# Transformer tower on one core: outputs signalled by bank, low parts made in the root's pause, half of the query products started after three turned tiles

### What does this kernel compute?

```python
# layer 0: Fourier attention, then a plain MLP, 256 -> 1024 -> 256
x = x + attn
x2 = layer_norm(x, ln2_g, ln2_b)
x = x + (relu(x2 @ w1 + b1) @ w2 + b2)
...
# layer 1: 8 experts, 256 -> 1024 -> 256, computed for all tokens, each weighted by a gate
y = sum(gate[:, e:e+1] * (relu(n @ W1[e] + b1[e]) @ W2[e] + b2[e]) for e in range(8))
...
# layer 2: 8 experts with three matrices, 256 -> 256 -> 256 -> 256
y = sum(gate[:, e:e+1] * (relu(relu(n @ w1[e] + b1[e]) @ w2[e] + b2[e]) @ w3[e] + b3[e]) for e in range(8))
```

### What was edited?

It does four things. (1) In the last unit of each of the three blocks, TensorE signals `last_outputs` after the second and the fourth tile, and VectorE's additions wait for the bank that they read rather than for all five tiles. (2) VectorE's first three subtractions that make low parts of matrices, before between the norm and the splitting of `XT`, are divided: the first is issued behind the norm's aggregates, ahead of the wait for the square root, the other two between the third and fourth tile of the splitting. (3) The fillers between turning and the first products go from 6, 6 and 8 to 3, 3 and 5. (4) In all four layers the first half of the first query products waits for three turned tiles instead of five. The same edit of `add` as below is made in the `L2f_` block, where the signal comes in the second of two passes over the tiles.

```diff
             last.then_inc(var_done, 1)
+            if meanwhile:
+                meanwhile()
             v.wait_ge(sd_done, norm_nth(s) + 1)
...
-        def split_vector(v, s):
+        def split_vector(v, s, between):
 
             for g in range(NT):
+                if g == FIRST_HALF:
+                    between()
                 x = tile(g)
                 v.wait_ge(xt_done, xt_count(s, g + 1))
...
             pe.wait_ge(in_attn[layer % 2], 16 * (layer // 2 + 1))
-            pe.wait_ge(xt_done, xt_all(s))
             u = 0
             for w in which:
                 for c in range(C):
                     for half in range(2):
+                        if u < 2:
+                            pe.wait_ge(xt_done, xt_count(s, FIRST_HALF) if u == 0 else xt_all(s))
...
+                    if end and g % 2 and g + 1 < NT:
+                        last.then_inc(sem("last_outputs"), 1)
                 last.then_inc(f_y, 1)
...
-                v.wait_ge(f_y, base + i * units + k + 1)
+                if not last:
+                    v.wait_ge(f_y, base + i * units + k + 1)
...
                 for g in range(NT):
+                    if last and g + 1 == NT:
+                        v.wait_ge(f_y, base + i * units + k + 1)
+                    elif last and g % 2 == 0:
+                        v.wait_ge(sem("last_outputs"), 2 * SPLITS.index(s) + g // 2 + 1)
...
             def start():
-
-                up_low(0, 0)
-                up_low(0, 1)
-                down_low(0, 0)
+                return [lambda: up_low(0, 0), lambda: (up_low(0, 1), down_low(0, 0))]
...
             def start():
-                for layer in range(3):
-                    low(0, 0, layer)
+                return [lambda: low(0, 0, 0), lambda: (low(0, 0, 1), low(0, 0, 2))]
...
             turn_tensor(pe, s, X, normed_of(s))
-            keep_busy(pe, 4, 6)
+            keep_busy(pe, 4, 3)
             ffn_tensor(pe, s, F1, [MLP], 1)
...
             turn_tensor(pe, s, X, normed_of(s))
-            keep_busy(pe, 4, 8)
+            keep_busy(pe, 4, 5)
             deep_tensor(pe, s, lambda: gate_tensor(pe, "L2f_", 2))
...
-            norm_vector(v, s, R0, X, taken=True)
             start, run = ffn_vector(v, s, F1, [MLP], 1)
-            start()
-            split_vector(v, s)
+            first, second = start()
+            norm_vector(v, s, R0, X, taken=True, meanwhile=first)
+            split_vector(v, s, second)
             run()
```

More of the change, by code:

```diff
@@ L273, in stats_vector, with norm_vector @@
             v.bn_stats(stats[0:n, g, :], src[0:n, g, :]).then_inc(stats_done, 1)
-        def norm_vector(v, s, src, dst, taken=False, then=None):
+        def norm_vector(v, s, src, dst, taken=False, then=None, meanwhile=None):
             m = len(cuts(s))
@@ L854, in h, with y @@
                     last.then_inc(f_h[half], 1)
-            def y(u, e, k):
+            def y(u, e, k, end):
                 f = k % nf
@@ L876, in body @@
                         bias_tensor(pe, s, k)
-                    y(base + i * units + k, len(bufs) * i + k // nf, k)
+                    y(base + i * units + k, len(bufs) * i + k // nf, k, not more and k == units - 1)
             h(base, 0)
@@ L1083, in step @@
                                              skip_group_check=True)
+                        if f and not ahead(1) and g % 2 and g + 1 < NT:
+                            last.then_inc(sem("last_outputs"), 1)
                 last.then_inc(f_y, 1)
@@ L1179, in add @@
                     .then_inc(f_gcur, 1)
-                v.wait_ge(f_y, DONE + e + 1)
+                if not last:
+                    v.wait_ge(f_y, DONE + e + 1)
                 v.wait_ge(f_gcur, E + e + 1)
@@ L2214, in _ @@
             s = "L1f_"
-            norm_vector(v, s, H, X, taken=True)
             start, run = ffn_vector(v, s, F1, [0, 1], E // 2, route1_vector(v))
-            start()
-            split_vector(v, s)
+            first, second = start()
+            norm_vector(v, s, H, X, taken=True, meanwhile=first)
+            split_vector(v, s, second)
             run()
```

### What did one profiled run look like?

The page is one execution under the profiler, slowest core; times in us unless marked ns, Lnnn a source line. Parts: engine busy times, 40 slices in busy tenths (PEclk is TensorE's granted clock), DMA queues, the critical chain, the costliest instruction groups (busy, mean ns, idle before and its releaser), DMA issues.

```text
span 978.2 us, 21488 instructions
## 1 busy us (share of the span) xinstructions
PE 915.9 (94%) x8840; PEld 785.7 (80%) x8840; DVE 470.9 (48%) x1220; ACT 438.8 (45%) x983; POOL 101.6 (10%) x130
## 2 busy tenths in 40 slices
PE   8988889999999989999999999999898998998996
PEld 6567577699999956579999999986778996775785
DVE  2489554311111133666555555554677885564110
ACT  0389474122121123457777776653135663432321
POOL 5200100223232111000000000001000001000332
PEclk9979989999999999699999999999889999959999
DMA  8100320578989720321112222000201200025692
GB/s 291 42 2 4 124 122 26 200 265 309 332 312 320 242 63 1 130 89 56 40 80 87 86 86 87 1 1 1 93 37 47 95 16 1 3 41 211 223 313 59
DMA packets 34730, 111.01 MB, mean 113 GB/s; under 512 B 15236, under 2 KB 23792, under 8 KB 28548
## 3 DMA queue, kind: packets, MB, share of 16 engines
q1 hardware_dynamic: 28048, 104.00, 29.2%
q0 software_dynamic: 6592, 5.73, 3.0%
HBM read 102.51 MB, written 7.18 MB: 112 GB/s over the span
## 4 chain that ended last, share of the span: by engine, by line
PE 77%; DVE 11%; issue 4%; DMA 4%; ACT 3%; POOL 0%; SPq 0%; POOLq 0%; DVEq 0%; ACTq 0%
PE banks L866 13%; PE banks L852 12%; PE banks L1513 11%; PE banks L1525 5%; PE banks L1064 5%; PE banks L306 4%; PE banks L362 3%; PE banks L1081 3%; DVE hT L671 2%; PE banks L1733 2%; PE banks L535 2%; PE banks L1867 2%; PE banks L392 2%; PE banks L443 1%; PE banks L746 1%
## 5 line engine op out<-in xcount | busy, mean ns | idle before, releaser
L866 PE MATMUL banks<-parts 128*128 128x256 f32 (+1 forms) x1080 | 140.3, 282 | 0.0
L866 PEld LDWEIGHTS banks<-parts 128*128 128x128 f32 (+1 forms) x1080 | 132.6, 184 | 1.2 <-DVE parts L957 0.7
L852 PE MATMUL banks<-parts 128*128 128x304 f32 x864 | 132.4, 302 | 0.8 <-DVE parts L348 0.7
L852 PEld LDWEIGHTS banks<-parts 128*128 128x128 f32 x864 | 122.7, 189 | 1.7 <-issue 1.2
L1513 PE MATMUL banks<-RO,arena 128*128 128x128 f32 x952 | 111.5, 275 | 0.0
L1513 PEld LDWEIGHTS banks<-RO,arena 128*128 128x128 f32 x952 | 110.1, 192 | 0.8
L957 DVE TENSOR_TENSOR parts<-feat,parts 128x304 fp32r<-128x304 f32 x144 | 67.8, 474 | 85.0 <-ACT parts L914 85.0
L306 PE MATMUL banks<-busy_x,busy_w 128*128 128x512 bf16 x396 | 106.3, 407 | 0.5 <-DVE arena L2202 0.4
L1591 DVE TENSOR_TENSOR hT<-banks,RO 128x512 f32<-128x512 f32 (+1 forms) x34 | 21.2, 625 | 142.8 <-ACT RO L1559 142.8
L913 ACT ACTIVATE feat<-banks,arena 128x304 f32<-128x304 f32 x144 | 74.0, 514 | 33.5 <-PE banks L852 33.4
L306 PEld LDWEIGHTS banks<-busy_x,busy_w 128*128 128x128 bf16 x396 | 40.1, 105 | 43.6 <-issue 10.0
(11 more groups left out here) (290 smaller groups left out, 1380.4 us busy)
## 6 DMA issues: line engine op xcount, KB each, us to landing
arena<-ffn_dram SPq DMA_DIRECT2D x17, 1792.0 KB, 7.4
arena<-ffn_dram SPq DMA_DIRECT2D x8, 2052.0 KB, 7.8
arena<-ffn_dram SPq DMA_DIRECT2D x17, 896.0 KB, 10.1
arena<-ffn_dram SPq DMA_DIRECT2D x8, 1028.0 KB, 8.7
arena<-ffn_dram SPq DMA_DIRECT2D x8, 1024.0 KB, 7.7
arena<-ffn_dram SPq DMA_DIRECT2D x8, 770.0 KB, 4.5
wA<-attn_dram SPq DMA_DIRECT2D x4, 1024.0 KB, 8.7
arena<-patches_dram SPq DMA_DIRECT2D x6, 432.0 KB, 6.5
```

What stands on the lines that cost most here:

```text
L852: last = pe.matmul(bank[2 * (k % 2) + half][:, 0:HT], w[:, k % 2, c, :], xx[:, c, x], start=(c == 0 and n == 0), stop=(c == C - 1 and n == 2))
L866: last = pe.matmul(y_bank(g), hid[:, k % 2, tile(g)], w[:, k % 2, :], start=(f == 0 and g % 2 == 0 and p == 0), stop=(f == nf - 1 and p == 2),
```

### How fast was the old version?

| what | value |
|---|---|
| measured, median of 3 runs | 983.31 us (979.32 to 988.15) |
| the profiled execution's own time | 979.9 us |
| its span | 978.2 us |
| mean granted TensorE clock, share of full speed | 0.951 |
| TensorE (PE) busy | 915.9 us, 94% |
| VectorE (DVE) busy | 470.9 us, 48% |
| ScalarE (ACT) busy | 438.8 us, 45% |
| output products L866, 1080 instructions | 140.3 us |
| hidden products L852, 864 instructions | 132.4 us |
| fillers L306, 396 instructions | 106.3 us |

### What was expected?

TensorE, busy for 94% of the span, was taken to bound the kernel; gains at seams of 2.4 + 1.6 + 2.6 = 6.6 us of 983.3 gave about 977 us, 8 times in 10 between 971.5 and 982.5.

### What happened to the run time?

Faster: a run takes 0.55% less time than it did.

The changed kernel takes 976.55 us (median of 20 runs, 974.48 to 981.2) against 982.55 us (20 runs, 977.07 to 992.59): ratio 0.9945, 95% interval 0.9929 to 0.9961, so about 5.4 us are gained. The profiled executions have spans of 973.3 us (changed) and 978.2 us (before), both with a mean granted clock of 0.951.

The account below looks back on a forecast made before the run.

Parts of the forecast that it names:

- starts of the blocks: Starts of the three expert blocks: 0.3 us each for L1 and L2 and 1.0 us for L0, sum 1.6 us gained.
- Ends of the three expert blocks: Last unit's outputs signalled by bank: each seam gives the 0.8 us TensorE idles behind 20 fillers, 2.4 us in all.
- additions start 2.2 us earlier, normalized tiles 1.9 us earlier: Block ends: VectorE starts after two of five tiles, some 2.2 us earlier; normalized tiles come about 1.9 us earlier.
- Query products: Waits for the last turned tile, 0.5 us at three layers and 1.1 us at the first, are covered: 2.6 us gained.
- Start of layer 1's block: First product idles 0.74 us and second half's weights 0.31 us for split tiles; 0.3 us gained.
- the first half starts 1 us earlier and the second half little earlier: L1 start: first half begins a microsecond earlier; second half still needs all five tiles, with VectorE's work one hidden subtraction less.
- The way to the other side: Nine fillers gone, the three blocks open at 1.2 instead of 2.4 GHz, an estimated 3 us lost in each; about 986 us.
- Start of layer 0's block: TensorE runs through six fillers of 2.04 us without a gap; three fewer give 1.0 us.
- three fewer fillers give their time back: L0 start: removing three of six gapless fillers, 2.04 us in all, gives 1.0 us.
- Start of layer 2's block: Start of the L2 expert block, taken at 0.3 us gained, as for L1.

### Why the time landed where it was predicted, and which terms did not

The changed kernel gains 5.4 us (ratio 0.9945, interval 0.9929 to 0.9961), 976.55 us measured against 977 us forecast. The main cause is two of its three parts: the first query products start after three of five turned tiles, and the additions at the end of each expert block start after the first bank of outputs. With the earlier query products alone the kernel took 977.52 us against 983.23 us (ratio 0.9932); with the outputs signalled by bank alone 979.38 us (0.9957); with the divided low parts and shorter fillers alone 982.72 us (0.9996, interval 0.9970 to 1.0022: not told from no change, nor from the 1.6 us forecast). The forecast was 6.3 to 6.6 us, made of 2.4 us for the ends of the blocks, 2.6 us for the query products and 1.6 us for the starts of the blocks. In the traces the first two came in somewhat larger, and the starts lost in layer 1 more than they were to give in all. That the total still fits is partly luck: errors of both signs cancel, and the three parts measured alone would make 6.7 + 4.2 + 0.4 = 11.3 us by their ratios, twice the gain of the whole. Why they do not add up is not shown; the intervals are wide, 3.8 to 9.6 us for the query products and 1.5 to 7.0 us for the ends.

Below, a turned tile is one that TensorE has transposed at a seam, and the times of seams are from one profiled execution of each kernel.

- **Ends of the three expert blocks, forecast 2.4 us; 2.9 us in the traces.** The step "additions start 2.2 us earlier, normalized tiles 1.9 us earlier" was wrong. It read 3.77 us as one unit's outputs, but that row counts 30 instructions where a unit has 15 (1080 in all over 72 units): the last two units stand back to back. The additions began 0.98 us before the outputs were complete, and the norm's statistics were done about 1.0 us earlier. The term survived because its bound was another: TensorE has 20 fillers behind the outputs (18 in layer 0), and little more than the 0.8 to 0.9 us of idle time behind these could be gained. The first tile was turned 4.16 us instead of 5.12 us after the outputs, directly behind the fillers; at the other two ends 3.82 instead of 4.82 us and 4.17 instead of 5.12 us.
- **Query products, forecast 2.6 us; 3.3 us in the traces.** From the first turned tile to the first query product the four layers went from 4.32, 4.19, 2.84 and 2.84 us to 3.06, 3.64, 2.12 and 2.11 us. The waits were read off rightly; beside them the first query product now follows the last turned tile directly (in layer 2 it starts 0.19 us after the start of that tile, 0.87 us before). From the first turned tile to the end of these products the four layers gained 1.10, 0.60, 0.76 and 0.78 us, so the gain is kept behind the seam. With this part alone the measured gain (0.9932) exceeds what the seams show, along with a mean granted clock of 0.9545 instead of 0.951. Why the clock gained is not settled.
- **Start of layer 1's block, forecast 0.3 us gained; 2.7 us lost.** The reasoning, that the first half starts 1 us earlier and the second half little earlier, held up to the gate: there the lead over the kernel before had grown by 0.3 us (423.24 to 429.69 us, then 420.18 to 426.29 us, 0.34 us less). But the divided low parts move the idle time from ahead of the first half to between the halves (0.73 us), and some 3 us later TensorE falls to 1.2 GHz for about 6.8 us (granted clock 0.66 over 10 us, against 1.00 before). First turned tile to last output took 234.78 us instead of 232.06 us. That the new start brings this is shown by runs: with that one start put back it took 232.04 us and the granted clock stayed 1.00; with the starts changed alone it took 234.79 us; and in the kernels with only the query products or only the signals by bank changed, 232.02 and 232.04 us. The gap alone does not do it: in layers 0 and 2 the same order left gaps of 0.71 and 1.31 us, and the granted clock stayed 1.00 over the 10 us behind them. What sets layer 1's start apart is open.
- **The way to the other side, that with nine fillers gone the three blocks would open at 1.2 GHz at an estimated 3 us each, named the right mechanism with the wrong trigger.** The 3 us came from no row, and layer 1's block lost 2.7 us, but it was the only one. With all fillers back in the changed kernel (6, 6 and 8), the stretch stood in layer 1's block unchanged (234.82 us). With three fillers in the gap between the halves instead, half of it went (233.28 us, granted clock 0.83 over the same 10 us, against 0.66). What brings the other half is open.
- **Start of layer 0's block, forecast 1.0 us; 0.4 us in the trace, and that isn't told from chance.** From turned tile to last output it went from 33.61 to 33.20 us, and it was 33.18 us with the fillers back, 32.98 and 33.83 us in two kernels with this start as before. The step "three fewer fillers give their time back" failed: TensorE then waited 0.71 us for the split tiles of the second half.
- **Start of layer 2's block, forecast 0.3 us.** Up to the gate's products the start gave 0.6 us: they came 8.93 us after the first turned tile before and 8.33 us in the changed kernel (8.92 us in two other kernels with this start as before). For the block as a whole the sign is not settled. From turned tile to last output it went from 105.73 to 103.43 us, but kernels with this start unchanged took 102.48 and 103.87 us. The trace of the kernel before has a stretch at 1.2 GHz there (48 products in 8.46 us, 6.91 us in each of the other seven kernels), with no wait between the halves ahead of it.

The Trainium skill, page "TensorE: Matmul & The Clock Gate", Part 1, says that a monitor passes either half or all of the clock pulses according to how busy the array has been of late. The traces agree on the two levels: in layer 1's block of the changed kernel every microsecond from 429 to 434 us has a granted clock of 0.50, and those from 420 to 428 and from 435 us on have 1.00. They agree in part on the cause: filling 0.73 us of idle time there shortened the slow stretch, but the gaps of layers 0 and 2 brought none.

The profiled pair adds up so. Of its 4.9 us the ends give 2.9 us, the query products 3.3 us, layer 0's and layer 2's blocks 0.4 and 2.3 us, and layer 1's block takes back 2.7 us; the remaining 1.3 us were lost elsewhere. Layer 2's attention, from query product to last projection, took 51.98 instead of 50.35 us, its 20 projection products 7.24 instead of 6.24 us, with a longer part at 1.2 GHz. The 2.3 us of layer 2's block are no merit of the change, but mostly the slow stretch that only the trace of the kernel before has.

### What carries over to other kernels?

Before reading a duration as that of one unit, check its instruction count against the group's total. When a first half is released early but the second half ends when it always did, the time gained turns into a gap inside the work, and where TensorE's idle time lies can matter more than how much there is. Whether it does differs from seam to seam, so look at the granted clock of the 10 us behind every seam that was moved, and try that seam's edit without the others where it falls below 1.00. A signal by bank is worth no more than the idle time behind the next thing in the queue, here 20 fillers. And parts that are measured alone need not add up to the whole.

### What did the runs show of the hardware that was not expected?

In layer 1's expert block a gap of 0.72 to 0.73 us between two halves of a product was followed by some 6.8 us at 1.2 GHz, in all three kernels that had it unfilled (234.78, 234.79 and 234.82 us for the block). In one of them, with all its fillers, TensorE idled no longer around it than in the kernel before: 0.79 and 0.72 us, against 0.80 and 0.74 us. The kernel with the gap filled took 233.28 us; the four kernels without it ran the same block in 232.02 to 232.06 us. In layers 0 and 2 of the changed kernel gaps of 0.71 and 1.31 us at the same point of the block left the granted clock at 1.00. So at layer 1's start the clock's answer repeated within 0.04 us from kernel to kernel, while in layer 2's block the time of unchanged code differed by up to 3.3 us (102.48 to 105.73 us).
